# An adaLN transformer block on eight cores: the bias table summed over five units, two of its tables loaded in the projection stage, weight maxima moved into units 7 to 10

**Profiler page.** The page is one execution under the profiler, slowest core; times in us unless marked ns, Lnnn a source line. Parts: engine busy times, 40 slices in busy tenths (PEclk is TensorE's granted clock), DMA queues, the critical chain, the costliest instruction groups (busy, mean ns, idle before and its releaser), DMA issues.

```text
span 531.6 us, 19022 instructions; the slowest of 8 cores (527.6 to 531.6 us)
## 1 busy us (share of the span) xinstructions
PE 498.0 (94%) x7858; PEld 214.5 (40%) x7858; DVE 464.9 (87%) x1355; ACT 356.5 (67%) x728; POOL 235.2 (44%) x459
## 2 busy tenths in 40 slices
PE   2799696999999999999999999999999999998986
PEld 2566342333333333333333333333333333565554
DVE  6858769999999999999999999999999766999994
ACT  6298400788888888888887888888888886222220
POOL 4045401454465677667776542223323333842102
PEclk9899968899999999999999999999999999999998
DMA  8933867114234242441332514334322000000000
GB/s 230 287 127 121 197 164 141 56 32 135 91 90 138 59 119 67 116 148 48 119 105 77 148 48 119 111 90 129 105 63 61 3 3 1 0 11 10 20 12 30
DMA packets 22742, 48.26 MB, mean 91 GB/s; under 512 B 4768, under 2 KB 14336, under 8 KB 22656
## 3 DMA queue, kind: packets, MB, share of 16 engines
q1 hardware_dynamic: 20608, 46.90, 31.1%
q0 software_dynamic: 2048, 0.15, 0.3%
HBM read 40.92 MB, written 5.96 MB: 88 GB/s over the span
## 4 chain that ended last, share of the span: by engine, by line
PE 72%; DVE 14%; ACT 4%; DMA 3%; POOL 3%; issue 2%; SPq 0%; DVEq 0%; POOLq 0%; ACTq 0%
PE p_acc L764 23%; PE p_log L752 15%; PE p_log L743 14%; PE p_max L734 10%; PE p_log L778 4%; DVE part_out L1046 2%; DMA k_scr<-part 2%; PE pv L450 1%; DVE qd L1193 1%; DMA q_st<-q_scr 1%; ACT bump L305 1%; ACT hT L315 1%; DVE f_raw L1189 1%; DVE f_raw L1187 1%; DVE f_raw L1180 1%
## 5 line engine op out<-in xcount | busy, mean ns | idle before, releaser
L1046 DVE CUSTOM_DVE_ANT_0 part_out<-p_max,sum_tab 128x512 bf16<-128x512 f32 x512 | 323.5, 687 | 24.1 <-PE p_max L734 23.7
L979 ACT ACTIVATE probs<-p_log 128x512 f32<-128x512 f32 x512 | 265.7, 604 | 65.5 <-PE p_log L752 64.8
L734 PE MATMUL p_max<-k_st,q_st 48*32 48x512 f16 x2048 | 183.1, 389 | 7.0 <-DMA q_st<-q_scr 4.7
L743 PE MATMUL p_log<-q_st,k_st 50*32 50x512 f16 x2048 | 160.5, 383 | 2.1 <-DVE p_acc L1097 2.1
L752 PE MATMUL p_log<-bias_win,pick 64*32 64x512 f16 x2048 | 159.6, 380 | 0.0
L764 PE MATMUL p_acc<-probs,v_st 128*17 128x512 f32 x1024 | 134.8, 598 | 0.0
L743 PEld LDWEIGHTS p_log<-q_st,k_st 50*32 50x32 f16 x2048 | 44.2, 91 | 120.0 <-ACT probs L979 103.8
L734 PEld LDWEIGHTS p_max<-k_st,q_st 48*32 48x32 f16 x2048 | 51.4, 91 | 59.3 <-DVE part_max L1046 39.1
L1269 POOL DMA_DIRECT2D q_st<-shiftT x64 | 37.1, 580 | 77.6 <-ACT shiftT L959 77.3
L752 PEld LDWEIGHTS p_log<-bias_win,pick 64*32 64x32 f16 x2048 | 52.1, 93 | 19.2 <-issue 0.2
L1276 POOL TENSOR_SCALAR neg_max<-row_max 128x4 f32<-128x4 f32 x32 | 7.1, 223 | 88.7 <-DVE row_max L1054 88.6
(11 more groups left out here) (167 smaller groups left out, 556.5 us busy)
## 6 DMA issues: line engine op xcount, KB each, us to landing
bias_win<-g_scr SPq DMA_DIRECT2D x64, 190.0 KB, 2.9
sum_tab<-g_scr SPq DMA_DIRECT2D x16, 736.0 KB, 4.4
k_st<-k_scr SPq DMA_DIRECT2D x30, 192.0 KB, 3.8
k_scr<-part SPq DMA_DIRECT2D x8, 384.0 KB, 4.4
q_st<-q_scr SPq DMA_DIRECT2D x32, 96.0 KB, 3.5
X<-in_x SPq DMA_DIRECT2D x4, 512.0 KB, 11.4
q_scr<-part SPq DMA_DIRECT2D x4, 384.0 KB, 3.1
f_raw<-in_w_gu SPq DMA_DIRECT2D x1, 1408.0 KB, 15.7
```

What stands on the lines that cost most here:

```text
L734: last = nc.tensor.matmul(p_max[lo:lo + COLS, n % MAX_SLOTS, :], q_st[side:side + STACK, b, at + lo:at + lo + COLS], k_st[side:side + STAC ...
L743: nc.tensor.matmul(p_log[lo:lo + COLS, bank_of(i, POS_LOG[kt]), :], k_st[side:side + rows, stack(i), kt * P + lo:kt * P + lo + COLS], q_st ...
L979: nc.scalar.activation(probs[:, kt, :], p_log[:, bank_of(i, POS_LOG[kt]), :], ACT.Exp).then_inc(s_prob, 1)
L1046: nc.vector.tensor_tensor_reduce(out=part_out[:, slot, :], in0=p_max[:, slot, :], in1=sum_tab[:, buf(s), at:at + CH], scale=1.0, scalar=-3 ...
```

**Old kernel.**

- time, median of 3 runs: 534.88 us
- the profiled execution's own time: 533.57 us
- its span (slowest core; all eight 527.6 to 531.6): 531.6 us
- busy PE, DVE, ACT, POOL: 94%, 87%, 67%, 44%
- chain that ended last, by engine: PE 72%, DVE 14%, ACT 4%, DMA 3%, POOL 3%, issue 2%
- sum_tab load, each (16 of them): 736 KB, 4.4 us to landing
- bias_win load, each (64 of them): 190 KB, 2.9 us to landing

**Task.**

```python
h = layernorm(x) * (1 + ca) + sa
q, k, v = heads(h @ w_in.T)                        # x: (4, 2048, 256), 16 heads of 16
bias = sum_k amp[h, k] * exp(-|sharp[h, k]| * (off[h, k] - (i - j))**2)
x = x + ga * softmax(q @ k.T / 4 + bias) @ v
h = layernorm(x) * (1 + cb) + sb
x = x + gb * fp4_linear(silu(fp4_linear(h, w_gate)) * fp4_linear(h, w_up), w_down)
# fp4_linear scales blocks of 16 values of input and weight by max|block| / 6
```

**Modification.** The 16 bumps are summed in units 0 to 4 instead of 0 to 6. The table goes to g_scr behind the store of unit 5, and the tables of heads 0 and 1 are loaded behind the stores of units 6 and 7 (before: head 0 behind that of unit 8, head 1 after the stacks of head 1). The four parts of the weights' block maxima go into units 6 to 9. The bumps are the first tile of the first stage, so that bias_win lies over them and no longer over w_in; the bias rows of head 0 no longer wait for the last values and are loaded ahead of the stacks of head 1. The stacks of head 2 and the bias rows of head 1 wait for the first logits and the last row maximum of step 1. The clearing of p_acc moves from behind the 32 row maxima to between them, and the first turn of the shift rows is one block earlier.

```diff
+            bump = sb("bump", [P, KG, GW], fp32)
             winT = sb("winT", [P, FC, 3 * D], fp32)
...
-            bump = sb("bump", [P, KG, GW], fp32)
...
-            table_units, weight_units = range(first_unit[2] - 1), range(first_unit[2], first_unit[NCK])
+            table_units, weight_units = range(first_unit[1] + 1), range(first_unit[1] + 2, first_unit[2] + 2)
...
-                        if g == NCK - 2 and j == 0:
+                        if g == NC - 1 and j == 1:
+
+                            sp.wait_ge(s_gpart, 1)
+                            for k in range(2):
+                                sp.dma_start(g_scr[k].rearrange("h (s w) -> (h s) w", w=GW), gpart[:, k, :]).then_inc(s_gst, 16)
+                        if g == NC - 1 and j == 2:
                             sp.wait_ge(s_gst, 32)
                             load_max_table(sp, 0)
-                    if g == NC - 1:
-
-                        sp.wait_ge(s_gpart, 1)
-                        for k in range(2):
-                            sp.dma_start(g_scr[k].rearrange("h (s w) -> (h s) w", w=GW), gpart[:, k, :]).then_inc(s_gst, 16)
+                        if g == NC - 1 and j == 3:
+                            load_max_table(sp, 1)
...
-                            if n == first_unit[NCK - 2]:
-                                scale_part(dve, link, 0)
+                            if n in weight_units:
+                                scale_part(dve, link, n - weight_units[0])
...
-        FIRST_SHIFT = 6
+        FIRST_SHIFT = 5
...
-                    load_stacks(sp, 1)
-                    load_max_table(sp, 1)
-                    sp.wait_ge(s_v, NCK)
-                    sp.wait_ge(s_gpart, 1)
                     for at in range(0, P, COLS):
                         load_bias(0, at)
+                    load_stacks(sp, 1)
+                    started(0, 0)
+                    sp.wait_ge(s_row, measured(NC - 1, ITEMS - 1))
                     load_stacks(sp, 2)
+                    load_max_table(sp, 2)
                     for at in range(0, P, COLS):
                         load_bias(1, at)
-                    sp.wait_ge(s_row, measured(NC - 1, ITEMS - 1))
-                    load_max_table(sp, 2)
...
-                    weigh = chain(dve, s_weigh)
-                    scale_weights = lambda k: scale_part(dve, weigh, k)
-                    dve.wait_ge(s_gpart, 1)
-                    for part_k in range(1, NCK):
-                        scale_weights(part_k)
                     for n in range(MERGED + 1):
                         row_part(*first_parts[n], n)
                     merge(0, MERGED)
                     for n in range(MERGED + 1, LEAD * ITEMS):
                         row_part(*first_parts[n], n)
+                        if n == MERGED + 3:
+                            dve.wait_ge(s_vst, NCK)
+                            nc.vector.memset(p_acc[:, :], 0.0).then_inc(s_setup, 1)
                     merge(1)
-                    dve.wait_ge(s_vst, NCK)
-                    nc.vector.memset(p_acc[:, :], 0.0).then_inc(s_setup, 1)
```

More of the change, by code:

```diff
@@ L571, in adaln_block_kernel @@
                  "s_pow", "s_rows"))
-            s_lnstep, s_lnroot, s_pstat, s_first, s_guc, s_weigh = (sem(n) for n in (
-                "s_lnstep", "s_lnroot", "s_pstat", "s_first", "s_guc", "s_weigh"))
+            s_lnstep, s_lnroot, s_pstat, s_first, s_guc = (sem(n) for n in (
+                "s_lnstep", "s_lnroot", "s_pstat", "s_first", "s_guc"))
             FSTEPS = 4
```

**Predicted.** TensorE at full clock was taken to pace the run behind 93 us, so only an earlier start counted: 1 + 1 + 1.8, near 4 us, gave 531 us, 0.7% faster, with 525 to 536 us in 8 of 10 cases.

**Effect.** The kernel now needs 3.1% more time.

The changed kernel takes 551.0 us (median of 4, 550.13 to 551.41) against 534.69 us (median of 4) beside it: a ratio of 1.0307, 95% interval [1.0277, 1.0337], slower. The profiled execution took 550.63 us. In some executions, of the kernel before too, cores run at a lower granted clock; here some do in all four of the changed kernel's and, to go by its 591.75 us, in one of the four of the kernel before, and since this is most of the difference, the ratio can't be read without it.

A forecast was written before the change was run, and what follows sets the result against it.

The forecast's parts named there:

- slower by over 2%: Whole kernel: the outcome of a time more than 2% above the kernel before, given a chance of 0.03.
- TensorE paces the run at full clock, and nothing there changes: Behind the 40 to 93 us where the change acts: only time saved from projection to first probabilities counts.
- I put the start 1 us earlier.: First score matmul, at 66.80 us before: earlier first table and added second table load about cancel; 1 us gained.
- the strongest way to the other side: Projection's end: both table loads delay the last chunks' key stores, stacks land 5 us later, kernel takes 537 us.
- The clock behind the wait: First thirteen microseconds behind TensorE's wait for the stacks, at clock 0.63: part comes back if the wait shrinks, 1 us.
- The sure term: Logit products waited 2.07 us for the accumulator's clearing behind the last row maximum; cleared earlier, they gain about 1.8 us.
- The moved weight passes: VectorE's weight passes moved into the projection: worth about nothing by itself, as VectorE still waited 1.28 us after them.

**Why the prediction was wrong.**

It forecast 531 us, slightly faster, and held slower by over 2% to be all but excluded. The kernel became 16 us slower: 551.0 for 534.7 us.

The main cause is TensorE's clock. On six of eight cores of the profiled execution the granted clock falls from 1.00 to 0.81 at about 49 us and comes back at about 207 us; a step then takes 12.22 instead of 10.80 us, and these cores end at 545.8 us on average, those at full clock at 534.7. These 11 us are the larger part. The step of the prediction that failed is its first sentence: behind the stage of the change "TensorE paces the run at full clock, and nothing there changes". In the program only the order of some loads changed there; but the clock of that stretch is settled ahead of it.

The table's part of the change (the five-unit sum and the early loads) is what brings the low clock about, as far as one chip shows: with the table alone put back as before it came in 0 of 4 executions (540.57 us), with the weights' maxima alone put back in 4 of 6, and with the loads behind the first logits alone put back in 6 of 6. Of this part the early loads are not what starts it: on all six cores the clock falls 3.3 to 4.6 us ahead of that core's first table load. What is left is the five-unit sum, and with it a wait of 1.96 us in which TensorE stops ahead of unit 6, 4 to 5.5 us ahead of the fall. With that wait cut to 0.86 us the kernel took 538.77 us and the clock fell in 1 of 5 executions. But the two cores that kept their clock had the same wait, a wait of 2.12 us put into the kernel before brought the low clock in only 2 of 10, and the five-unit sum put there alone, with the wait of 1.97 us in it, in 3 of 10. These runs went to other chips than the changed kernel, so either more than the sum and its wait is needed or the chips differ; what starts the fall stays open.

The other 5 us are seen on the cores at full clock too: 534.7 us on average, for 529.7 of the cores before. So without the low clock the forecast would have missed as well, with 5 us lost where it has 4 us gained. Point by point:

- "I put the start 1 us earlier." It came later: the first scores start at 67.77 to 71.74 us instead of 63.93 to 66.80. The stacks wait less for a busy DMA (3.57 for 5.90 us to land on one core), but the key stores wait behind the tables, and ScalarE waits for these, 2.1 us on that core and up to 4.4 on others. The prediction named this as the strongest way to the other side and gave it 537 us; it should have stood in the sum.
- The clock behind the wait was counted as 1 us given back. On core 4 the wait shrank from 4.68 to 2.13 us and the clock behind it was 0.87 instead of 0.63, as this core was free of the limit. The mechanism was right; what it was worth in time no run shows by itself.
- "The sure term", 1.8 us from clearing the accumulator earlier. The logits no longer wait and start 3.6 us earlier on one core (89.23 for 92.81 us). It was given back one step later: TensorE waits 3.0 us at step 1 for the shift rows, a load of 2 KB that takes 8.1 us instead of about 2. The change also puts the stacks of head 2, a table and the bias rows of head 1 behind the first logits, 2,072 KB issued from 90.7 to 95.9 us, where this load starts at 95.3. The prediction did not follow these loads. With them alone put back the wait is gone on all cores, and the cores at full clock take 530.7 us, on another chip, instead of 534.7.
- The moved weight passes were held to be worth nothing. That holds with the table as before: the kernel took 540.57 us with the passes moved and 540.5 us with them in their old place. With the table of the changed kernel, where VectorE ends the projection later, putting them back cost time: four cores at full clock took 538.2 to 545.0 us, where two of the changed kernel, on another chip, took 533.4 and 536.0.

With the wait of TensorE cut and the later loads put back, all else as changed, the kernel took 535.56 us, 1.0021 [0.9995, 1.0047] of the kernel before, with the low clock in 1 of 10 executions. Within that interval these two orders of the work account for the loss, and the rest of the change is worth nothing that can be measured; the changed kernel itself did not run on that chip.

**What to carry to other kernels.**

Read the granted clock core by core before reading any wait: here a stage of 10 us settled the clock of the 150 us behind it, and neither busy shares nor the chain of waits shows that. Count how often a low clock comes on one chip, with the kernel before beside it. Where an early start frees a wait, follow the loads that are tied to that start, as they now meet the next small transfer that the path needs. A table loaded early on a queue that also carries the stores of the running stage holds these stores up, here so that ScalarE waited 1.5 to 4.4 us.

**What the runs showed of the hardware.**

On core 0 of the changed kernel the limited clock lasted from 48.5 to about 207 us and ended with TensorE 5.00 of 5 us busy. Its level was 0.81, between TensorE's two; within that time, from 90 to 96 us, the clock was at the lower of the two, 0.50, and then at 0.81 again. It comes to pairs of cores: 2 and 3 with the other six at full clock in one execution, 0 and 1 in another. Cores so limited took some 11 to 16 us longer than those at full clock, and as the time is that of the slowest core, one pair is enough. A load of 2 KB from GpSimd's queue took 8.1 us instead of about 2 while SyncE's queue held 2,072 KB.
